# Second attention of a fused two-layer network: the softmax shares move from the probabilities to the weighed latents, and the vector engine's two-SBUF-operand instructions go

**Profile.** How to read it: one execution, slowest core, us unless ns; L and a number is a source line. 1 busy time by engine, 2 the same in 40 slices (tenths; PEclk the granted TensorE clock), 3 DMA queues, 4 the chain that set the end, 5 groups by cost and what they waited for, 6 DMA issues and landing times.

```text
span 165.5 us, 2989 instructions; the slowest of 8 cores (163.5 to 165.5 us)
## 1 busy us (share of the span) xinstructions
PE 150.0 (91%) x1133; PEld 124.7 (75%) x1133; DVE 97.9 (59%) x250; ACT 67.5 (41%) x189; POOL 71.1 (43%) x96
## 2 busy tenths in 40 slices
PE   7379998999999999999998993588999899999993
PEld 7234676677899999999987972556767689999981
DVE  1536997778744152442476479999962569961211
ACT  3203766755382141302135543353783353322230
POOL 1702899899400040301021159999000119999000
PEclk9957999999999999999999999555899999999999
DMA  5999999999999300000069964300000000000000
GB/s 71 238 309 316 329 333 337 328 348 298 325 315 317 143 0 0 4 0 0 0 212 296 263 280 143 143 0 4 0 0 0 2 4 0 0 0 4 0 0 32
DMA packets 4622, 22.31 MB, mean 135 GB/s; under 512 B 640, under 2 KB 1152, under 8 KB 2944
## 3 DMA queue, kind: packets, MB, share of 16 engines
q1 hardware_dynamic: 4608, 22.13, 41.6%
HBM read 21.99 MB, written 0.13 MB: 134 GB/s over the span
## 4 chain that ended last, share of the span: by engine, by line
PE 72%; DVE 16%; DMA 4%; ACT 3%; issue 2%; SPq 1%; POOL 0%; ACTq 0%
PE ps L736 9%; PE ps L525 6%; PE ps L756 6%; PE ps L412 5%; PE ps L370 4%; PE ps L462 4%; DMA w_qkv<-in_w 4%; PE ps L470 4%; DVE P L1337 4%; PE ps L534 3%; PE ps L434 3%; PE ps L421 3%; PE ps L625 2%; PE ps L661 2%; PE ps L680 2%; DVE l1m L1330 2%
## 5 line engine op out<-in xcount | busy, mean ns | idle before, releaser
L1402 POOL TENSOR_TENSOR rs<-ve,negh 128x1 f32<-128x1 f32 x11 | 6.6, 609 | 59.3 <-DVE ve L1040 32.4
L1389 DVE SCALAR_TENSOR_TENSOR rope_place<-SG,cw,ps 128x176 f32<-128x176 f32 x16 | 6.1, 394 | 10.6 <-ACT SG L1004 10.6
L756 PE MATMUL ps<-fuse_place,QT 128*128 128x256 f32 (+1 forms) x50 | 12.2, 381 | 0.1
L1004 ACT ACTIVATE SG<-ps 128x176 f32<-128x176 f32 x18 | 5.7, 318 | 16.0 <-PE ps L736 15.3
L661 PE MATMUL ps<-SM,P 128*128 128x128 f32 x32 | 6.6, 342 | 5.9 <-DVE P L1337 5.8
L1447 POOL TENSOR_TENSOR bacc<-bacc,btmp 128x256 f32<-128x256 f32 x15 | 11.3, 755 | 1.2
L525 PEld LDWEIGHTS ps<-HT,mlp_place 128*128 128x128 f32 x96 | 11.0, 192 | 0.1
L525 PE MATMUL ps<-HT,mlp_place 128*128 128x128 f32 x96 | 11.0, 275 | 0.0
L661 PEld LDWEIGHTS ps<-SM,P 128*128 128x128 f32 x32 | 4.2, 169 | 8.2 <-DVE P L1337 7.5
L370 PE MATMUL ps<-w_qkv,HT 128*128 128x512 f32 (+1 forms) x16 | 8.4, 698 | 2.0 <-DMA w_qkv<-in_w 2.0
L756 PEld LDWEIGHTS ps<-fuse_place,QT 128*128 128x128 f32 (+1 forms) x50 | 9.0, 189 | 1.4 <-ACT QT L1019 0.5
(11 more groups left out here) (267 smaller groups left out, 413.8 us busy)
## 6 DMA issues: line engine op xcount, KB each, us to landing
fuse_place<-in_w SPq DMA_DIRECT2D x4, 1158.0 KB, 15.7
mlp_place<-in_w SPq DMA_DIRECT2D x4, 1056.0 KB, 12.8
mlp_place<-in_w SPq DMA_DIRECT2D x3, 768.0 KB, 27.3
mlp_place<-in_w SPq DMA_DIRECT2D x4, 512.0 KB, 22.7
fuse_place<-in_w SPq DMA_DIRECT2D x2, 1024.0 KB, 11.5
fuse_place<-in_w SPq DMA_DIRECT2D x1, 1152.0 KB, 6.3
w_moe<-in_w SPq DMA_DIRECT2D x1, 1056.0 KB, 18.9
fuse_place<-in_w SPq DMA_DIRECT2D x1, 1056.0 KB, 7.5
```

What stands on the lines that cost most here:

```text
L756: p = x.matmul(bank[2][:, 0:256], HMT[g % 2][0:n, i * 128:i * 128 + 128], moe_down(c)[0:n, :], start=c == 0, stop=c == MOE_CHUNKS - 1, ski ...
```

**Starting point.**

| what | value |
|---|---|
| time, median of 3 runs | 167.41 us (167.07 to 167.75) |
| the profiled execution's own span, slowest core (core 4) | 165.5 us; all cores 163.5 to 165.5 us |
| busy share of the span | PE 91%, DVE 59%, ACT 41%, POOL 43% |
| the chain that ended last | PE 72%, DVE 16%, DMA 4%, ACT 3% |
| L1326, DVE row maximum, reads PSUM | x8, mean 685 ns |
| L1335, DVE reciprocal of 128x2 | x8, mean 158 ns |
| L1270, DVE 64x512, one operand in PSUM and one in SBUF | x2, mean 690 ns |
| L967, ACT exponential of 128x256 | x16, mean 473 ns, and 200 ns (median) to read out each sum |
| L975, ACT copy of 128x512 from PSUM | x8, mean 587 ns |
| L981, ACT copy of 128x128 from PSUM | mean 267 ns |
| POOL splits in the second attention | from 96.96 to 115.8 us without a pause |
| four transposes, L661, first pair in the chain (113.40 us) | 1.12 us, granted clock about 0.5 |

**Reference program.**

```python
# B, S, H, D = 4 x 256 tokens, 16 heads of 128; KVC = 64 latents, QC = 192
c_kv = _lin(hidden_states, W_DKV_w, W_DKV_b)
k = _lin(c_kv, W_UK_w, W_UK_b).reshape(b, s, H, D)
v = _lin(c_kv, W_UV_w, W_UV_b).reshape(b, s, H, D)
c_q = _lin(hidden_states, W_DQ_w, W_DQ_b)
q = _lin(c_q, W_UQ_w, W_UQ_b).reshape(b, s, H, D)
scores = jnp.einsum('bqhd,bkhd->bhqk', q, k) * scale      # scale = 1/sqrt(128)
probs = jax.nn.softmax(scores, axis=-1)
attn = jnp.einsum('bhqk,bkhd->bqhd', probs, v).reshape(b, s, H * D)
output = _lin(attn, W_O_w, W_O_b)
```

**Change tried.** The queries are scaled by the negative of 1/sqrt(128) as they leave PSUM, so the scores come out negated and scaled, the row maximum becomes a minimum, and the bias is one tensor_scalar for each head, with the pointers to `rrn` as scalars. The probabilities are left unnormalized. PE spreads each row's reciprocal sum over 64 rows by multiplying its broadcast column with the identity (into the pair's own score bank), ACT copies the result to SBUF (`RB`), and DVE multiplies the weighed latents in PSUM by it into `UT` (128x128). The order of the pairs changes on all three engines; a score bank is free again only when `RB` of its pair is copied.

```diff
--- before.py
+++ after.py
@@ -207,12 +207,12 @@
     CDP = [sb(f"CD{n}", [128, SEQ], R32) for n in ("hi", "lo")]
     CQ = sb("CQ", [128, 2, TILE])
     CN = sb("CN", [128, NT, KVC])
-    rr = sb("rr", [128, L1H])
-    rrs = sb("rrs", [128, L1H])
+    rrn = sb("rrn", [128, L1H])
     PB = [P[i][:, :, :].rearrange("p h n -> p (h n)").rearrange("p (i n) -> p i n", i=2) for i in range(3)]
     PN = PTd
     l1m = sb("l1m", [128, 8, 10])
     UT = [sb(f"UT{i}", [128, 128]) for i in range(2)]
+    RB = [sb(f"RB{i}", [128, 128]) for i in range(2)]
 
     pr = sb("pr", [128, EXPERTS + 8])
     rp = sb("rp", [128, EXPERTS + 8])
@@ -638,7 +638,7 @@
             e.wait_ge(*at("cdl", 1))
             e.wait_ge(*at("ql", j // 4, 1))
             if j >= 3:
-                e.wait_ge(*at("l1e", j - 3))
+                e.wait_ge(*at("rb", j - 3))
             elif j == 2:
                 e.wait_ge(*at("ql", 1, 1))
             for i in range(2):
@@ -649,7 +649,7 @@
             p.then_inc(*mark("l1s", j))
 
         def l1_turn(j):
-            e.wait_ge(*at("l1n", j))
+            e.wait_ge(*at("l1e", j))
             if j == 0:
                 e.wait_ge(*at("cn", 1))
                 e.wait_ge(*at("fn", 6))
@@ -660,6 +660,14 @@
                     s = 2 * i + kc
                     p = x.transpose(bank[4 + j % 2][:, s * 128:s * 128 + 128], PB[j % 3][:, i, kc * 128:kc * 128 + 128], ident)
             p.then_inc(*mark("l1t", j))
+
+        def l1_turn_shares(j):
+
+            e.wait_ge(*at("l1r", j))
+            for i in range(2):
+                p = x.matmul(bank[l1_score_bank[j % 3]][64 * i:64 * i + 64, 0:128], l1m[:, j, 8 + i:9 + i].to_broadcast([128, 64]), ident,
+                             start=True, stop=True)
+            p.then_inc(*mark("rt", j))
 
         def l1_weigh(j):
 
@@ -682,7 +690,7 @@
 
         def l1_rest():
 
-            e.wait_ge(*at("rr2"))
+            e.wait_ge(*at("rrn"))
             e.wait_ge(*at("xb"))
             x.matmul(bank[2][:, 0:256], ident, X[:, 0, :], start=True, stop=False, skip_group_check=True)
             e.wait_ge(*at("bacc"))
@@ -691,21 +699,17 @@
         l1_score(0)
         l1_score(1)
         fuse_vo(7)
-        l1_score(2)
         l1_rest()
-        for j in range(6):
+        for j in range(8):
             l1_turn(j)
-            if j + 3 < 8:
-                l1_score(j + 3)
+            if j >= 1:
+                l1_weigh(j - 1)
+            l1_turn_shares(j)
+            if j + 2 < 8:
+                l1_score(j + 2)
             if j >= 1:
                 l1_out(j - 1)
-            l1_weigh(j)
-        l1_turn(6)
-        l1_out(5)
-        l1_turn(7)
-        l1_weigh(6)
         l1_weigh(7)
-        l1_out(6)
         l1_out(7)
 
 
@@ -945,7 +949,8 @@
         def queries(g, i):
             e.wait_ge(*at("latq", g))
             r = slice(64 * i, 64 * i + 64)
-            x.copy(QH[r, 4 * g:4 * g + 4, i, :], bank[6 + g][r, :].rearrange("p (j n) -> p j n", j=4)).then_inc(*mark("qh", g, i))
+            x.activation(QH[r, 4 * g:4 * g + 4, i, :], bank[6 + g][r, :].rearrange("p (j n) -> p j n", j=4), ACT.Copy,
+                         scale=-SC).then_inc(*mark("qh", g, i))
 
 
         e.wait_ge(*at("vk", 1))
@@ -964,8 +969,8 @@
             if j >= 3:
                 e.wait_ge(*at("l1t", j - 3))
             for i in range(2):
-                p = x.activation(PB[j % 3][:, i, :], bank[l1_score_bank[j % 3]][:, i * 256:i * 256 + 256], ACT.Exp, bias=l1m[:, j, 4 + i:5 + i], scale=SC,
-                                 accum_out=l1m[:, j, 6 + i:7 + i])
+                p = x.activation(PB[j % 3][:, i, :], bank[l1_score_bank[j % 3]][:, i * 256:i * 256 + 256], ACT.Exp, bias=l1m[:, j, 4 + i:5 + i],
+                                 scale=-1.0, accum_out=l1m[:, j, 6 + i:7 + i])
             p.then_inc(*mark("l1e", j))
 
         def l1_turned(j):
@@ -974,24 +979,20 @@
                 e.wait_ge(*at("l1w", j - 2))
             x.copy(PN[j % 2][:, :], bank[4 + j % 2][:, :]).then_inc(*mark("pn", j))
 
-        def l1_weighed(j):
-            e.wait_ge(*at("l1w", j))
+        def l1_shares(j):
+            e.wait_ge(*at("rt", j))
             if j >= 2:
-                e.wait_ge(*at("l1o", j - 2))
-            x.copy(UT[j % 2][:, :], bank[l1_bank[j % 2]][:, 0:128]).then_inc(*mark("ut", j))
-
+                e.wait_ge(*at("ut", j - 2))
+            x.copy(RB[j % 2][:, :], bank[l1_score_bank[j % 3]][:, 0:128]).then_inc(*mark("rb", j))
+
+        l1_exp(0)
         for j in range(8):
-            if j >= 2:
-                l1_turned(j - 2)
-            l1_exp(j)
-            if j == 1:
+            if j + 1 < 8:
+                l1_exp(j + 1)
+            if j == 0:
                 fused(7)
-            if j >= 2:
-                l1_weighed(j - 2)
-        l1_turned(6)
-        l1_turned(7)
-        l1_weighed(6)
-        l1_weighed(7)
+            l1_turned(j)
+            l1_shares(j)
         turn_copy(4, 0)
         e.wait_ge(*at("turnA", 4, 0))
         e.wait_ge(*at("turnV", 4, 0))
@@ -1267,8 +1268,9 @@
         def queries_low(g, i):
             e.wait_ge(*at("qh", g, i))
             r, other = slice(64 * i, 64 * i + 64), slice(64 - 64 * i, 128 - 64 * i)
-            x.tensor_tensor(QH[other, 4 * g:4 * g + 4, i, :], bank[6 + g][r, :].rearrange("p (j n) -> p j n", j=4),
-                            QH[r, 4 * g:4 * g + 4, i, :].bitcast(F32), ALU.subtract).then_inc(*mark("ql", g, i))
+            x.scalar_tensor_tensor(out=QH[other, 4 * g:4 * g + 4, i, :], in0=bank[6 + g][r, :].rearrange("p (j n) -> p j n", j=4),
+                                   scalar=-SC, in1=QH[r, 4 * g:4 * g + 4, i, :].bitcast(F32), op0=ALU.mult,
+                                   op1=ALU.subtract).then_inc(*mark("ql", g, i))
 
         def latent(t):
             e.wait_ge(*at("ckvt", t))
@@ -1309,9 +1311,8 @@
         normalize(3, 1)
         latent_low(0)
         e.wait_ge(*at("rr"))
-        x.tensor_copy(rr[:, :], bank[2][:, 256:272])
-        x.tensor_scalar(rrs[:, :], bank[2][:, 256:272], SC, None, ALU.mult).then_inc(*mark("rr2"))
-        e.wait_ge(*at("rr2"))
+        x.tensor_scalar(rrn[:, :], bank[2][:, 256:272], -SC, None, ALU.mult).then_inc(*mark("rrn"))
+        e.wait_ge(*at("rrn"))
         turn_copy(3, 1)
         queries_low(0, 0)
         queries_low(0, 1)
@@ -1319,31 +1320,40 @@
         queries_low(1, 0)
         queries_low(1, 1)
 
-        def l1_max(j):
+        def l1_least(j):
 
             e.wait_ge(*at("l1s", j))
             e.wait_ge(*at("table"))
-            x.tensor_reduce(l1m[:, j, 0:2], bank[l1_score_bank[j % 3]].rearrange("p (i n) -> p i n", i=2), AX_X, ALU.max).then_inc(*mark("dv"))
+            x.tensor_reduce(l1m[:, j, 0:2], bank[l1_score_bank[j % 3]].rearrange("p (i n) -> p i n", i=2), AX_X, ALU.min).then_inc(*mark("dv"))
             e.wait_ge(*now("dv"))
-            x.tensor_tensor(l1m[:, j, 2:4], l1m[:, j, 0:2], rr[:, 2 * j:2 * j + 2], ALU.add).then_inc(*mark("dv"))
-            e.wait_ge(*now("dv"))
-            x.scalar_tensor_tensor(out=l1m[:, j, 4:6], in0=l1m[:, j, 2:4], scalar=-SC, in1=rrs[:, 2 * j:2 * j + 2], op0=ALU.mult,
-                                   op1=ALU.add).then_inc(*mark("l1b", j))
-
-        def l1_norm(j):
+            for i in range(2):
+                bk = rrn[:, 2 * j + i:2 * j + i + 1]
+                p = x.tensor_scalar(l1m[:, j, 4 + i:5 + i], l1m[:, j, i:i + 1], bk, bk, ALU.add, ALU.subtract)
+            p.then_inc(*mark("l1b", j))
+
+        def l1_share(j):
             e.wait_ge(*at("l1e", j))
-            x.reciprocal(l1m[:, j, 8:10], l1m[:, j, 6:8]).then_inc(*mark("dv"))
-            e.wait_ge(*now("dv"))
-            x.tensor_tensor(PB[j % 3][:, :, :], PB[j % 3][:, :, :], l1m[:, j, 8:10].unsqueeze(2).to_broadcast([128, 2, SEQ]),
-                            ALU.mult).then_inc(*mark("l1n", j))
-
-        for j in range(9):
-            if j < 8:
-                l1_max(j)
-            if j == 1:
-                latent(1)
+            x.reciprocal(l1m[:, j, 8:10], l1m[:, j, 6:8]).then_inc(*mark("l1r", j))
+
+        def l1_weighed(j):
+            e.wait_ge(*at("l1w", j))
+            e.wait_ge(*at("rb", j))
+            if j >= 2:
+                e.wait_ge(*at("l1o", j - 2))
+            x.tensor_tensor(UT[j % 2][:, :], bank[l1_bank[j % 2]][:, 0:128], RB[j % 2][:, :], ALU.mult).then_inc(*mark("ut", j))
+
+        l1_least(0)
+        l1_least(1)
+        latent(1)
+        l1_share(0)
+        for j in range(8):
             if j >= 1:
-                l1_norm(j - 1)
+                l1_weighed(j - 1)
+            if j + 1 < 8:
+                l1_share(j + 1)
+            if j + 2 < 8:
+                l1_least(j + 2)
+        l1_weighed(7)
 
         e.wait_ge(*at("l1o", 7))
         e.wait_ge(*at("rest"))
```

**After the run.** New time over old: 0.965, so faster.

The kernel after takes 161.61 us (161.27 to 161.95) against 167.58 us for the kernel before beside it: the ratio is 0.965 with a 95% interval of 0.962 to 0.967, so about 6 us are gone. The prediction was 162.6 us, with a range of 160.3 to 165.2.

What follows compares the result with a forecast made beforehand. DVE bounds the pairs until 113.4 us, then PE. After the change: transposes from 101.3, plus 17.5, tail 2.5, half clock 2: 123.3 against 127.54, some 4.2 saved; with 0.6 more, 4.8. Forecast 162.6 us, range 160.3 to 165.2.

Steps and rivals of the forecast that it cites:

- DVE bounds the first half of the stage, and its small instructions are long because of GpSimd: Second attention, kernel before: DVE busy 6.26 of 6.40 us until 113.4 us; two 128x2 instructions' length read as waiting for POOL.
- The terms of a pair: Second attention, kernel after: each pair needs 1.3 us on DVE, 2.3 on PE and 2.2 on ACT.
- 2.5 us for a pair, because three engines hand work to each other: Second attention: PE, ACT and DVE stand close together and work in turn, so 2.5 us a pair, 17.5 to the eighth's transposes.
- The first transposes 2.5 us after the first reading of the scores: Start of the second attention: transposes follow one score, minimum, bias and exponential, at about 101.3 us.
- 2.5 us for the tail: End of the second attention: after the eighth pair's transposes at 118.8 us, its tail takes 2.5 us, to 121.3.
- 2 us for a stretch at half clock: Second attention: PE still waits at the start, so 2 us are added for half clock, giving 123.3 us.
- 0.6 us more from GpSimd and the clock in the experts: Experts behind the attention: 0.6 us more saved for POOL's and the clock's share, 4.8 us in all.
- the experts move up whole: Experts behind the second attention: bound by PE and waiting for the attention, they move up by its some 4.2 us saved.
- Slower if the hand-overs make a pair 3.5 us at half clock: Second attention: score bank held and ACT's strict order make the stage as long or longer, 168.5 us; slower 0.05.

**Why the prediction was right.**

Main cause. In the kernel before, DVE had three instructions a pair with both tensors in SBUF, and each waited for GpSimd, which split the experts' weights from SBUF to SBUF all the while. That cost the second attention 8.7 us: with the splits held back, and no other difference, the stage took 19.6 us instead of 28.3. The kernel after has none of these instructions, and its stage takes 22.2 us with the splits beside it and 22.2 us without. Its form costs 2.6 us more by itself, so 8.7 - 2.6 = 6.1 us are left in the stage, and 6.0 us were measured on the whole (167.58 to 161.61 us, ratio 0.965). The forecast of 162.6 us had this mechanism right; several of its terms were off, and that they add up to within 1 us is in part luck.

- **DVE bounds the first half of the stage, and its small instructions are long because of GpSimd: right.** The bias of 128x2 numbers took 1.58 us beside a split and 0.16 us once GpSimd was done. Replaced alone, in the kernel before, the two bias instructions saved 3.0 us (164.78 us, ratio 0.981); two such instructions put back alone, into the kernel after, cost some 4.6 us (ratio 0.992 against 0.965). The stage then took 26.2 us instead of 22.2 on cores whose clock stayed at 1.00, so the waits alone are worth 4.0 us there; on the slowest core, whose clock was down to 0.66 for a while, it took 28.0 us.
- **The terms of a pair: PE and ACT right, DVE somewhat too low.** For DVE I took 1.3 us, it was 0.68 + 0.46 + 0.16 + 0.29 = 1.6: the two small tensor_scalars take 0.46 us together and the multiply of the weighed latents 0.29, where the forecast had about 0.5 for all three. It made no difference, since PE bounds the pairs. For PE I took 2.3 us, it was 2.35. For ACT I took 2.2 us, and two exponentials with their sums and two copies took the same (2 x (0.47 + 0.20) + 0.59 + 0.28).
- **2.5 us for a pair, because three engines hand work to each other: mis-sized.** A steady pair took 2.35 us, which is PE's own work; the hand-overs added nothing to it. From the first pair's transposes to the eighth's it took 15.7 us (101.91 to 117.62) where the forecast had 17.5; about half of the difference lies in the first of these seven steps, which took 1.66 us because nothing is weighed in it yet.
- **The first transposes 2.5 us after the first reading of the scores: right** (99.41 to 101.91 us). **2.5 us for the tail: mis-sized.** From the eighth pair's transposes to the end it took 4.0 us (117.62 to 121.62), as two multiplies of weighed latents and two output products still follow each other. These 1.5 us too little and the pairs' 1.8 us too much nearly cancel, which is luck.
- **2 us for a stretch at half clock: missed.** The granted clock stayed at 1.00 in the whole second attention, on all eight cores. PE was busy 2.98 us of the 4 from 99 to 103 us and all of the time from there to 115 us; in the kernel before it was busy 1.71 us of the same 4, and the clock was 0.54 in the next 4. I had kept the half clock of the kernel before as if it were a property of the stage. It came from DVE's waits and was not what bound the kernel: PE kept busy with 39 spare matmuls, at a clock of 1.00, left the kernel before as slow as it was (ratio 1.000, 0.996 to 1.003; stage 28.3 us). This is the largest of the terms that were off. The 0.6 us of the next point worked against it, and so did the core from which the forecast was worked out: its stage took 28.8 us, the others' 28.3.
- **0.6 us more from GpSimd and the clock in the experts: missed.** From the router's matmul to the last addition the kernel takes 32.4 us before and 32.5 us after. GpSimd did finish its seven splits faster (17.6 us instead of 18.8), but it ends at 115.2 us, nine ahead of the router's matmul at 124.6, so this is worth nothing. That the experts move up whole was right.
- **Slower if the hand-overs make a pair 3.5 us at half clock: did not come.** What did lengthen a pair was something else, the order of the work on PE. The kernel after weighs a pair behind the transposes of the next one (the stagger). With the weighing put back into the pair's own turn, so that PE changes four times a pair between outputs of 64 and of 128 rows instead of twice, a pair took 2.65 us, without a wait for another engine, and the kernel 163.5 us. Without the stagger but with the two 64-row groups side by side, the kernel took 161.4 us. So the stagger gains its 1.9 us by sparing changes of shape and not by time for the other engines.

On the last point the Trainium skill, "TensorEngine Tiling (Array Packing)", section "Key Properties", states that a change of tiling mode drains TensorE. The rows fit this: in the steady pairs four transposes behind 64-row outputs take 0.59 us, behind 128-row outputs 0.44. That a drain is what takes the time is not shown; the runs show only what the order costs.

**What to carry to other kernels.**

Where VectorE and GpSimd work at the same time, compare the length of the same VectorE instruction beside GpSimd and without it, before any thought is given to its size: an instruction of 128x2 numbers that takes 1.6 us instead of 0.16 waits, and two of them on the loop between the scores and the exponential were worth 4.0 of the 6.1 us that this stage gained. Replace such instructions by forms with one SBUF tensor (pointer scalars, the other tensor from PSUM), even if that adds work on engines with room; here 2.6 us of added work bought 8.7 us. A low TensorE clock beside a waiting TensorE is first to be read as the shadow of another bound, and then tried: with the clock held at 1.00 the kernel before kept its time, while the kernel with the two instructions put back lost 1.8 us on a core whose clock had fallen to 0.66.

**What was not expected of the hardware.**

- The order of matmuls on PE matters by itself: four changes a pair between 64-row and 128-row outputs instead of two cost 0.30 us a pair (2.65 us against 2.35), about 0.15 us each, with no engine waited for.
- An fp32 matmul of 128x128 took 0.22 us at full clock (30 of them in 6.70 us).
- GpSimd loses little by the contention: seven splits took 18.8 us beside the three VectorE instructions and 17.6 us without them, while VectorE's three took 17.5 us instead of 8.1.
